# Dummy products at stage openings, and values weighted by halves of a row's tiles

## The chip, the cores and the metric

The kernel runs on one core of one Trainium2 chip. A core has five engines: TensorE (PE, matrix products, with weight loads shown apart as PEld), VectorE (DVE), ScalarE (ACT), GpSimd (POOL) and SyncE (SP, which issues DMAs). Times are device microseconds of one execution; the median of several runs counts. TensorE's clock has two levels, 1.2 and 2.4 GHz; the profile shows as the granted clock 0.50 for the lower and 1.00 for the higher.

## The reference

The input x is 4 batches of 1024 tokens of width 128. Eight layers follow each other, each added to x after a layer norm of x:

```python
x = x + attn_a0(ln(x))   # a state-space scan
x = x + ffn0(ln(x))      # linear: weight quantized to int4, bias, LoRA
x = x + attn_b0(ln(x))   # 16 query heads, one key/value head, causal
x = x + ffn0(ln(x))
x = x + attn_a1(ln(x))   # one head, causal
x = x + ffn1(ln(x))      # small attention, then 8 experts, top 2
x = x + attn_b1(ln(x))   # 16 heads of width 8, full attention
x = x + ffn1(ln(x))
```

The layer ffn1 holds two parts. The first is a small attention over the batches: position i of batch s attends to position i of the batches 0 to s, with 16 query heads and 8 key/value heads of width 8. A projection follows, added to x. The second part is a layer norm, a router (softmax over 8 experts, the two best), a table of at most 1280 tokens per expert, two matrix products with a gelu between them, and a weighted addition back to the tokens.

## The kernel before, in words

The program is a row of eight stages: scan, linear, causal attention with a shared key, linear, causal attention with one head, experts, full attention, experts. Each stage is a block in which every engine has its own written order of instructions and waits on semaphores; `end_stage` puts a barrier of all engines after each. The 4096 tokens stand as 32 tiles of 128 in SBUF (`X`); four rows of eight tiles (`NJ`) are the batches. `core.ident` is the identity in float32 and `core.identb` in bfloat16.

At its opening each stage has DVE compute the layer norm's scale and shift from statistics (some 20 short operations), then DVE and ACT write normalized tiles, while SP loads the weights. PE's first instruction waits for weights or normalized tiles; it then transposes the tiles, ACT copies the results, and PE multiplies by the weights. In the linear stage (`ffn`) PE makes three turns (`turn`), and then waits for `weff_made`, the effective weight that DVE builds in a chain of small operations; `outputs(g)` are the products, and DVE's `finish(g)` adds them to X.

The experts' stage (`experts`) works on rows 0 to 3. In it:

- `products(r)`: query times key for row r against each earlier row t, elementwise, 1024 columns an instruction (`product`, L1582). DVE makes those that are not in `POOL_PRODUCTS`; before, POOL makes all three of row 2 and one of row 3.
- `scores(r)` sums them over the head width (L1876), subtracts the largest; ACT takes exponentials; `weights(r)` on DVE divides by the sum and multiplies the values of every row t by their weights (`weighted`, L1586, 1024 columns each). For row 1 POOL makes the one with t = 0 (`POOL_VALUES`).
- PE's `turn(("C", r, c))` (L2076), c = 0 or 1, transposes the weighted values of four of the row's eight tiles and sums over t in the same products: 4(r+1) of them, each shown as two instructions. It waits for `valued_dve` and `valued_pool` of the whole row. ACT copies, PE projects (L2106), and DVE's `attended(r)` adds and takes statistics, `scale_row(r)` scales, PE turns the result (L2081) and makes the router's logits (L2112).
- `choose(r)` on DVE finds the two best experts; PE's `counts(r)` counts tokens per expert (L2123 to L2130); `slots(r)` on DVE makes the addresses; POOL's `send(r)` scatters row r's tokens to the expert tables in DRAM by 16 indirect DMAs (L1709).
- After the last send SP loads the first expert's rows, and PE begins with `rows_turned(0)` (L2176), then `hidden` (L2189) and `outputs` (L2202) for each expert.

PE's order in the middle of the stage is: router's turn and logits of row r-1, both turns C of row r, counts of row r-1, projection of row r, and then the next. DVE's order is the list of calls that the diff shows. DVE and POOL work through their lists strictly in order.

## Time and profile before

| | |
|---|---|
| median of 3 runs | 2768.92 us (2768.14 to 2771.08) |
| the profiled execution | 2771.2 us |
| its span, first to last instruction | 2769.5 us |
| mean granted TensorE clock | 0.914 |
| PE, share of the span | 83% |
| DVE | 72% |
| ACT | 53% |
| POOL | 32% |

The profile comes from one execution. Busy time is time in which an instruction of that engine ran; matrix products overlap each other, and PE's busy time is their union. Idle time is given with what released the engine (in square brackets in a timeline). The stages begin at about 0, 310, 339, 1153, 1182, 1327, 1677 and 2418 us.

### The profile page before, as it was taken

The numbers are of one execution on the slowest core, as the hardware profiler recorded it, in microseconds if no ns is written. First come the engines' busy times: TensorE is split into PE (matmuls) and PEld (weight loads), VectorE is DVE, ScalarE is ACT, GpSimd is POOL, SyncE is SP. The second block draws the span as 40 slices with busy tenths as digits, with TensorE's granted clock in tenths as the row PEclk, the third lists the DMA queues.
The fourth block names the chain that finished last, engine by engine and source line by source line (L and its number), as shares of the span: only waits on it lengthen the run. The fifth ranks groups of instructions, "written<-read, shape, count | busy, mean of one in ns | idle before, by whom it ended". The sixth has DMA issues, their size and how long they took to land. (4 is left out here: it accounts for less than half of the span.)

```text
span 2769.5 us, 40603 instructions
## 1 busy us (share of the span) xinstructions
PE 2297.8 (83%) x15191; PEld 1110.9 (40%) x15232; DVE 1988.8 (72%) x3776; ACT 1474.9 (53%) x2007; POOL 889.5 (32%) x946
## 2 busy tenths in 40 slices
PE   6887589999999999778655974999999999874695
PEld 2333344344344343446543751223222222264474
DVE  7999877677777776746683327899999999467232
ACT  6776355546456445333522221788888888652231
POOL 4666311011101101210264443660633510135444
PEclk8999789999999999899867995999999999976898
DMA  3000011011110110000212322213031130021233
GB/s 111 0 0 0 20 31 31 8 31 24 23 25 16 31 24 9 3 4 1 82 36 81 91 87 62 48 32 58 13 57 34 28 61 14 14 86 37 86 94 127
DMA packets 234915, 112.04 MB, mean 40 GB/s; under 512 B 179040, under 2 KB 219232, under 8 KB 234720
## 3 DMA queue, kind: packets, MB, share of 16 engines
q1 hardware_dynamic: 225504, 90.29, 14.2%
q0 software_dynamic: 9216, 19.15, 2.0%
q8 instruction: 122, 2.00, 0.3%
q14 instruction: 73, 0.60, 0.1%
HBM read 32.42 MB, written 35.03 MB: 24 GB/s over the span
## 5 line engine op out<-in xcount | busy, mean ns | idle before, releaser
L2664 DVE TENSOR_REDUCE full_mxh<-full_p 128x1 f32<-128x512 f32 x1024 | 622.8, 678 | 33.1 <-PE full_p L2755 33.1
L2599 ACT ACTIVATE full_PT<-full_p 128x1024 f32<-128x1024 f32 x512 | 524.2, 1024 | 132.7 <-PE full_p L2767 120.5
L2755 PE MATMUL full_p<-full_KT,full_QT 48*128 48x512 bf16 x1024 | 349.9, 396 | 20.3 <-issue 15.5
L1044 DVE TENSOR_TENSOR mqa_sums<-mqa_sums,mqa_pT 128x1024 f32<-128x1024 f32 x224 | 308.9, 1419 | 55.8 <-ACT mqa_pT L950 43.4
L950 ACT ACTIVATE mqa_pT<-mqa_pS 128x1024 f32<-128x1024 f32 x224 | 220.7, 1023 | 215.2 <-PE mqa_pS L1205 143.8
L2784 PE MATMUL full_pO<-full_PT,full_V 128*9 128x256 f32 x4096 | 317.8, 382 | 10.7 <-ACT full_OT L2581 7.7
L2767 PE MATMUL full_p<-full_QM,full_KT 64*128 64x512 bf16 x1024 | 310.5, 384 | 0.8 <-DMA full_QM<-full_Q 0.8
L1205 PE MATMUL mqa_pS<-mqa_qT,mqa_kT 128*128 128x512 f16 x1152 | 279.6, 381 | 6.9 <-ACT mqa_pT L950 5.6
L859 POOL TENSOR_TENSOR mqa_q<-mqa_qn,mqa_q 128x1024 f16<-128x1024 f32 x32 | 76.7, 2397 | 602.4 <-DVE mqa_q L1020 602.4
L1827 ACT ACTIVATE moe_QKV<-moe_ps 128x512 f32<-128x512 f32 (+1 forms) x192 | 99.3, 526 | 264.9 <-PE moe_ps L2189 263.4
L1224 PE MATMUL mqa_pO<-mqa_pT,mqa_kv 128*64 128x512 f32 x896 | 218.4, 609 | 0.0
L1727 POOL DMA_INDIRECT parts<-moe_y,moe_place x160 | 153.2, 957 | 183.5 <-DVE moe_y L2031 140.2
L1205 PEld LDWEIGHTS mqa_pS<-mqa_qT,mqa_kT 128*128 128x128 f16 x1152 | 102.5, 98 | 199.4 <-issue 73.3
L393 POOL TENSOR_TENSOR scan_dBu<-scan_Bs,scan_du 128x1024 f32<-128x1024 f32 x64 | 150.9, 2360 | 93.6 <-DVE scan_state L491 69.6
L1709 POOL DMA_INDIRECT rows_in<-moe_X,moe_slot_in x128 | 134.9, 1054 | 89.7 <-DVE moe_slot_in L1966 52.5
L491 DVE TENSOR_TENSOR_SCAN scan_state<-scan_dA,scan_dBu 128x1024 f32<-128x1024 f32 x64 | 146.4, 2287 | 17.4 <-ACT scan_dA L587 14.8
L2005 DVE TENSOR_SCALAR moe_QKV<-moe_ps,moe_ln2w,moe_ln2b 128x512 f32<-128x512 f32 (+1 forms) x48 | 32.1, 717 | 161.0 <-PE moe_ps L2176 160.9
L2202 PE MATMUL moe_ps<-moe_W,moe_QKV 128*128 128x128 f32 x1280 | 145.9, 275 | 0.0
L2202 PEld LDWEIGHTS moe_ps<-moe_W,moe_QKV 128*128 128x128 f32 x1280 | 144.7, 192 | 1.1 <-issue 1.0
L2189 PE MATMUL moe_ps<-moe_QKV,moe_W 128*128 128x512 f32 (+1 forms) x384 | 142.7, 528 | 0.0
L2767 PEld LDWEIGHTS full_p<-full_QM,full_KT 64*128 64x128 bf16 x1024 | 57.1, 94 | 210.4 <-issue 187.5
L2516 POOL TENSOR_TENSOR full_Z<-full_OS,full_osum 128x64 f32<-128x64 f32 x64 | 18.0, 302 | 370.5 <-DVE full_osum L2656 370.1
(430 smaller groups left out, 3829.2 us busy)
## 6 DMA issues: line engine op xcount, KB each, us to landing
moe_rows<-rows_in SPq DMA_DIRECT2D x32, 264.0 KB, 4.3
moe_W<-in_moe_w SPq DMA_DIRECT2D x32, 256.0 KB, 3.3
parts<-zeros SPq DMA_DIRECT2D x32, 256.0 KB, 4.2
rows_in<-zeros SPq DMA_DIRECT2D x20, 264.0 KB, 4.9
moe_HA<-parts SPq DMA_DIRECT2D x8, 512.0 KB, 6.5
moe_odd<-parts SPq DMA_DIRECT2D x8, 512.0 KB, 7.2
parts<-moe_y,moe_place POOLq DMA_INDIRECT x160, 2.2
moe_rows<-rows_in SPq DMA_DIRECT2D x16, 132.0 KB, 4.4
```

Source lines behind the costliest of these rows:

```text
L393: pool.tensor_tensor(dBu[:, n % 2, :], Bs[:, n % 2, :], du[:, b % 2, :], ALU.mult)\
L950: act.activation(exps(g, half).rearrange("p a c -> p (a c)"), pS[:, half].rearrange("p a c -> p (a c)"), ACT.Exp, scale=16.0 / UNIT ** 2). ...
L1044: dve.tensor_tensor(total, total, exps(g, half), ALU.add).then_inc(s["summed"], 1)
L1205: ins = pe.matmul(pS[:, half, c, :], kT[:, b % 2, v, bass.ts(kt, P)], qT[:, qt, HB * half + 4 * c:HB * half + 4 * c + 4, :].rearrange("p h ...
L1224: ins = pe.matmul(pO[64 * par:64 * par + 64, half, :], kv[:, b % 2, kt, DH:2 * DH], exps(g, half)[:, par, :], start=(kt == 0), stop=(kt == ...
L1727: pool.indirect_dma_start(out=ex.parts, out_offset=bass.IndirectOffsetOnAxis(ap=place[:, u, t:t + 1], axis=0), in_=y[:, u, t, :], in_offse ...
L2202: ins = pe.matmul(ps[:, 6 + m % 2, bass.ts(j, D)], hT[:, f, bass.ts(t0 + j, P)], W2[:, u, f, :], start=(f == 0), stop=(f == FC - 1))
L2599: act.activation(PT[:, j % 4, :], p2[:, 2 * (j % 2):2 * (j % 2) + 2, :].rearrange("p a c -> p (a c)"), ACT.Exp).then_inc(s["exped"], 1)
L2664: dve.tensor_reduce(mxh[:, u % 2, j // 2, 1 - j % 2, half:half + 1], bank_of(key), AX.X, ALU.max)\
L2755: pe.matmul(bank_of(key), QT[rows, b % 2, pr, bass.ts(qt, P)], KT[rows, b % 2, pr, bass.ts(half, 512)], start=True, stop=True).then_inc(s[ ...
L2767: ins = pe.matmul(p2[:, 2 * par + half, :], KT[rows, b % 2, pr, bass.ts(kt, P)], QM[rows, u % 2, bass.ts(half, 512)], start=True, stop=True)
L2784: ins = pe.matmul(pO[32 * c:32 * c + DH + 1, bass.ts(part, 256)], V1[:, b % 2, kt, 2 * pr + par, :], PT[:, (2 * kt + par) % 4, 512 * half ...
```

## The change

Three things change. PE gets dummy products: `keep_busy` multiplies the bfloat16 identity by itself, repeated to 512 columns, n times into a PSUM bank that the stage uses later. They stand at the openings of all stages but the scan (8 in the linear stage and 5 more before its wait for `weff_made`; 13, 12, 13 and 13 in the others), and 9 in the experts' stage before the first expert's rows, behind a new wait for the last send. In the experts' stage POOL makes one product of row 2 instead of three, and DVE makes the other two, in a call between `choose(0)` and `slots(0)`; DVE's products of row 3 move from behind `slots(1)` to before it. And the values are weighted by halves: all values of the row's first four tiles, then all of the last four, each half with its own signal, and PE's turn c waits for its own half.

```diff
+    def keep_busy(self, pe, bank, n):
+        moving = self.identb[:].rearrange("p (o c) -> p o c", o=1).to_broadcast([P, 4, P])
+        for _ in range(n):
+            pe.matmul(bank, self.identb[:], moving, start=True, stop=True)
...
+                core.keep_busy(pe, pY[:, 2, :], 8)
                 pe.wait_ge(s["loaded"], 16 * 3)
...
                 turn(2)
+                core.keep_busy(pe, pY[:, 2, :], 5)
                 pe.wait_ge(s["weff_made"], 1)
...
+                core.keep_busy(pe, pS[:, 1, 1, :], 13)
...
+                core.keep_busy(pe, pS[:, 1, 512:1024], 12)
                 pe.wait_ge(s["loaded"], 48)
...
-    POOL_PRODUCTS = {1: (), 2: (0, 1, 2), 3: (0,)}
+    POOL_PRODUCTS = {1: (), 2: (0,), 3: (0,)}
...
-        def weighted(eng, r, t):
+        def weighted(eng, r, t, c):
+            x = slice(c * NJ * NKV // 2, (c + 1) * NJ * NKV // 2)
...
-            return eng.tensor_tensor(heads(buffer_of(r)[:, t]), w, vals(t), ALU.mult)
+            return eng.tensor_tensor(heads(buffer_of(r)[:, t])[:, x], w[:, x], vals(t)[:, x], ALU.mult)
...
-                    for t in POOL_VALUES[r]:
-                        ins = weighted(pool, r, t)
-                    ins.then_inc(s["valued_pool"], 1)
+                    for c in range(2):
+                        for t in POOL_VALUES[r]:
+                            ins = weighted(pool, r, t, c)
+                        ins.then_inc(s["valued_pool"], 1)
...
-                    for k in range(n):
-                        if k not in POOL_VALUES[r]:
-                            ins = weighted(dve, r, k)
-                    ins.then_inc(s["valued_dve"], 1)
+                    for c in range(2):
+                        for k in range(n):
+                            if k not in POOL_VALUES[r]:
+                                ins = weighted(dve, r, k, c)
+                        ins.then_inc(s["valued_dve"], 1)
...
                 scale_row(0)
                 weights(1)
                 choose(0)
+                products(2)
                 slots(0)
                 scores(2)
                 attended(1)
                 scale_row(1)
                 weights(2)
                 choose(1)
+                products(3)
                 slots(1)
-                products(3)
                 scores(3)
...
+                core.keep_busy(pe, ps[:, 7, :], 13)
...
-                            pe.wait_ge(s["valued_dve"], r)
+                            pe.wait_ge(s["valued_dve"], 2 * (r - 1) + c + 1)
                             if POOL_VALUES[r]:
-                                pe.wait_ge(s["valued_pool"], r)
+                                pe.wait_ge(s["valued_pool"], c + 1)
...
+                pe.wait_ge(s["sent"], 16 * 2 * TILES)
+                core.keep_busy(pe, ps[:, 5, :], 9)
                 rows_turned(0)
...
+                core.keep_busy(pe, p2[:, 3, :], 13)
                 pe.wait_ge(s["loaded"], 16 * 6)
```

## Rows read from the trace of the kernel before

**Rows 1.** The page, part 4: the last chain's shares of the span by engine.
```profile
PE 7%; DVE 2%; POOL 2%; issue 1%; DMA 1%; ACT 0%; SPq 0%; POOLq 0%; DVEq 0%
```

**Rows 2.** Windows: stretch, length, busy us (instructions) of PE, PEld, DVE, ACT, POOL; PEclk, DMA.
```profile
309.59:313.76 4.17, 0.00 (x0) 0.00 (x0) 3.59 (x20) 0.20 (x1) 0.00 (x0) 0.50 0.13 35
...
1326.68:1332.55 5.87, 0.00 (x1) 0.01 (x1) 5.15 (x25) 1.23 (x4) 2.97 (x15) 0.50 0.23 51
```

**Rows 3.** Timeline, PE: start, us, engine, line, operation, tiles, shape, count, [idle before, releaser].
```profile
371.45 1.87 PE L1205 MATMUL mqa_pS<-mqa_qT,mqa_kT 128*128 128x512 f16 x4 [1.27 <-ACT mqa_kT L916]
373.54 0.63 PE L1211 MATMUL mqa_pS<-mqa_below,identb 128*128 128x512 bf16 x1 [0.22 <-issue]
```

**Rows 4.** Windows, from real work at an opening to the clock's rise.
```profile
321.75:326.27 4.52, 4.52 (x21) 4.52 (x22) 2.53 (x9) 0.60 (x1) 2.48 (x2) 0.50 0.00 0
344.96:353.57 8.61, 7.88 (x27) 6.12 (x28) 4.69 (x10) 2.80 (x5) 4.88 (x11) 0.50 0.00 1
1187.74:1193.25 5.51, 5.51 (x13) 3.11 (x14) 0.00 (x0) 1.79 (x3) 3.38 (x8) 0.50 0.01 3
...
1683.05:1691.60 8.55, 7.86 (x17) 4.76 (x18) 3.42 (x9) 5.55 (x11) 0.00 (x0) 0.50 0.00 1
2423.91:2432.29 8.38, 7.84 (x23) 6.04 (x24) 1.66 (x5) 4.66 (x10) 0.00 (x0) 0.50 1.05 376
```

**Rows 5.** Timelines of DVE (linear stage) and PE (last stage).
```profile
326.43 0.69 DVE L189 TENSOR_TENSOR X<-X,ffn_pY 128x512 f32<-128x512 f32 x1 [0.97 <-PE ffn_pY L262]
...
2426.58 3.78 PE L2096 MATMUL moe_ps<-moe_Wqkv,moe_turned_rows 128*128 128x256 f32 x8 [0.54 <-ACT moe_turned_rows L1756]
...
2433.82 3.87 PE L2096 MATMUL moe_ps<-moe_Wqkv,moe_turned_rows 128*128 128x256 f32 x16
```

**Rows 6.** Last stage, row 1: timelines of POOL, DVE and PE, and one window.
```profile
2454.99 7.06 POOL L1582 TENSOR_TENSOR moe_even<-moe_QKV 128x1024 f32<-128x1024 f32 x3 [19.64 <-ACT moe_QKV L1765]
2462.00 1.96 POOL L1586 TENSOR_TENSOR moe_odd<-moe_E,moe_QKV 128x1024 f32<-128x1024 f32 x1
...
2459.70 2.44 DVE L1924 SCALAR_TENSOR_TENSOR moe_cand<-moe_dist,moe_e 128x64 f32<-128x64 f32 x1
...
2470.95 0.23 DVE L1957 TENSOR_SCALAR moe_room<-moe_ps 128x64 f32<-128x64 f32 x1 [4.00 <-PE moe_ps L2130]
...
2464.11 6.55 PE L2076 MATMUL moe_ps<-ident,moe_odd 128*128 128x128 f32 x32 [5.04 <-POOL moe_odd L1586]
...
2464.10:2469.85 5.75, 5.74 (x27) 5.75 (x28) 2.51 (x13) 0.60 (x1) 0.00 (x0) 0.50 0.00 0
```

**Rows 7.** Timeline of DVE, first expert stage, row 1.
```profile
1363.69 3.29 DVE L1586 TENSOR_TENSOR moe_odd<-moe_E,moe_QKV 128x1024 f32<-128x1024 f32 x1
...
1376.76 0.22 DVE L1957 TENSOR_SCALAR moe_room<-moe_ps 128x64 f32<-128x64 f32 x1 [2.65 <-PE moe_ps L2130]
```

**Rows 8.** Timeline of DVE, last stage, around slots(1).
```profile
2495.24 2.94 DVE L1949 SCALAR_TENSOR_TENSOR moe_X<-moe_second,moe_X 128x8 f32<-128x8 f32 x1
2499.99 0.23 DVE L1957 TENSOR_SCALAR moe_room<-moe_ps 128x64 f32<-128x64 f32 x1 [1.81 <-PE moe_ps L2130]
...
2502.31 3.50 DVE L1582 TENSOR_TENSOR moe_odd<-moe_QKV 128x1024 f32<-128x1024 f32 x3
```

**Rows 9.** Timelines of PE, DVE and POOL, last stage, row 3's turn and after.
```profile
2526.52 9.65 PE L2076 MATMUL moe_ps<-ident,moe_odd 128*128 128x128 f32 x64 [1.49 <-DVE moe_odd L1586]
...
2538.81 1.28 DVE L1897 TENSOR_TENSOR moe_HA<-moe_HA,moe_ps 128x512 f32<-128x512 f32 x2
...
2539.06 0.96 POOL L1709 DMA_INDIRECT rows_in<-moe_X,moe_slot_in  x1 [12.98 <-DVE moe_slot_in L1966]
```

**Rows 10.** One window, and the chain of waits: from the last send to the first expert's products.
```profile
2581.19:2584.18 2.99, 0.00 (x0) 0.00 (x1) 0.00 (x0) 0.00 (x0) 0.00 (x0) 0.50 0.62 170
...
2587.03 9.80 PE moe_ps L2189 x24
...
2607.60 8.60 PE moe_ps L2189 x24
```

## Prediction

> **What bounds the kernel now.** I read the page's chain of work first: its by-engine shares reach back only to the last stage, and there PE leads, POOL's sends are next and DVE's share is as large [rows 1]. So no engine bounds the whole; each stage has to be read from the timeline. The program is a row of eight stages with a barrier after each, and the change touches two kinds of place. First, the openings. The busy times by window show PE idle from a stage's first instruction to its own first real one: 4.17 us in the first linear stage and 5.87 in the first expert stage [rows 2], and as much or a little more, up to 6.3, in the four others of that kind; the granted clock is low in all. After it PE works another 4.5 to 8.6 us at the low clock before the clock is granted in full [rows 4], and the stage hangs on that work. Second, the middle of the two expert stages. There the path goes PE, DVE, PE down to the slots of row 2 (the program's third of four), and from these POOL's 32 sends of 1.26 us run to the end of the routing. POOL waits 12.98 us for these slots [rows 9], so each microsecond by which they come earlier is one off the stage, as long as row 3's slots keep up.
>
> **Dummy products at the openings.** A cold product of 512 columns: four took 1.87 us with 0.63 for one alone, so the pace is (1.87-0.63)/3 = 0.41 us [rows 3]. Thirteen take 0.63+12x0.41 = 5.6 us, twelve 5.1, eight 3.5. They fit into idle stretches of 5.87 and 4.17 us [rows 2], so they delay nothing; the five after the third turn in a linear stage take 2.3 us, about as long as PE waits there for DVE's effective weight (0.1 is left open). Without this cover a dummy costs 0.41 us each.
>
> What they buy is the clock. Work before the rise, in the trace: an unbroken run in the linear stage lifted it after 4.52 us; with pauses it took 5.5 to 8.6 us [rows 4]. In 5.6 us of unbroken products the clock should thus rise mostly before or around the real start. PE's work in the cold stretches is 4.52 (twice), 7.88, 5.51, 7.84 and 6.9, and 7.86 us [rows 4] (the second linear stage is taken like the first, and the first expert stage has 6.9 where the last has 7.84). Full clock halves it: eight products L2096 take 3.78 us cold and sixteen 3.87 us warm [rows 5]. Half of the sum (45.0) is 22.5 us. Not all is path: ACT's copies between the products and DVE's own work hide a part. In the linear stage DVE waits just 0.97 us for the second group's product [rows 5], and something similar for the first, so 1.9 of 2.26 us counts; in the others I take three quarters. That gives 17 to 18 us if every opening ran warm throughout. It will not: the real work starts with transposes and pauses for ACT, and thin stretches let the clock fall in this trace too: the sixteen products at the warm pace [rows 5] end at 2437.7, and from 2464.10 the granted clock is 0.50 again [rows 6]. I take six tenths: 10.6 us; bounds 3 and 17.5.
>
> The Trainium skill's page "TensorE: Matmul & The Clock Gate" (Part 1) says that PE's clock drops to half rate when PE has been idle and returns only under sustained work. Taken strictly, warmth bought before the barrier's idle time would be lost at the first pause, and the openings would give near their lower bound; it is a rival below.
>
> **Dummies before the experts' rows.** They are queued behind the wait for the last send, and PE's first transposes behind them. The rows arrive 2.99 us after it [rows 10]; nine dummies cold take 3.9 us to pass (3.3 if the clock rises underway), so they delay the first transposes by 0.3 to 0.9 us. Cold costs in the trace: the first 24 products took 9.80 instead of 8.60 us [rows 10], and the transposes ahead of them, halved likewise, some 0.9 more, 2.1 in all. Of this a fast clock leaves 0.3 or so. Net 2.1-0.3-0.8 = +1.0 us a stage, 2.0 in all; bounds -1 and +3.
>
> **Expert stages, row 1.** Before, POOL makes three products for row 2 (7.06 us) and then its value product for row 1 (1.96), and PE's turn of row 1 waits for it, 5.04 us before 2464.11 [rows 6]. Now POOL has one product (7.06/3 = 2.35), then two halves: 1.0 each by half of 1.96, or 1.96 again if nothing were saved by halving; I take 1.0. The first half is there at 2454.99+2.35+1.0 = 2458.4, before PE is free at 2464.11-5.04 = 2459.1. So the turn starts 5.0 us earlier. DVE's side: its choice stalled under POOL's instruction, 2.44 us for an operation that takes 0.22 elsewhere, and again soon after, 3.6 us in all [rows 6]; that goes. Its two new products cost 2x1.17 (three took 3.50 [rows 8]) = 2.3 us, and stand in DVE's 4.0 us wait for the counts [rows 6]. DVE had done its choice 4.0 us ahead of 2470.95, at 2466.95; now at 2466.95-3.6+2.3 = 2465.65; PE's counts 2470.9-5.0 = 2465.9. The slots of row 0 come 5.0 us earlier in the last stage. In the first expert stage POOL starts later relative to DVE: DVE's value product stalls to 3.29 us, and the wait for the counts is just 2.65 us [rows 7]. DVE had ended its choice at 1376.76-2.65 = 1374.1; less some 3.0 of stalls, plus 2.3, that is 1373.4 against 1376.76, so 3.3 us there.
>
> **Row 2 and the products of row 3.** DVE's half products cost more: 0.64 each (two of 512 columns in 1.28 [rows 9]) against 1.17/2 = 0.58, or +0.4 us for six, +0.5 for eight. PE is busy with the router's products until the values are there, so row 2's halves bring nothing. DVE's three products of row 3 (3.50 us) move from behind slots(1) to before it. There DVE waited 1.81 us, after a stall of 2.94 [rows 8] in its last small operation under POOL's product. Now the three meet that product of 2.4 us instead. If both are served one after the other they end at choice + 5.9; the slots of row 1 then come some 1.8 us later than PE's counts would allow, and scores(3) starts 3.5-1.8 = 1.7 us earlier; 1.0 in the first expert stage, where the wait was shorter. Nothing waits for the later send(1): POOL is idle 12.98 us after it [rows 9].
>
> The Trainium skill's page "SBUF — State Buffer" ("SBUF: two separate sides") says that a DVE instruction with two SBUF inputs and a GpSimd instruction that reads SBUF exclude each other for a whole instruction. The stalls of rows 6 and 7 agree. By it DVE's moved products always lose POOL's 2.4 us; without it the gain would be 3.5.
>
> **Row 3's turn.** It started at 2526.52 after waiting 1.49 us for all of DVE's four value products [rows 9]. With the first halves ready at half time it starts when PE is free: -1.5 us, now PE-bound. Its 9.65 us stay. Slots of row 2: 5.0+1.7+1.5 = 8.2 us in the last stage; 3.3+1.0+1.5 = 5.8 in the first. Row 3's slots follow row 2's at the same distance as before, when POOL's sends ran on without a gap, so the gain is carried to the last send. Together 14.0 us; bounds 5 (DVE late everywhere) and 20 (no port conflict, clock up sooner in the turns).
>
> **Sum.** 10.6+2.0+14.0 = 26.6. The profiled execution took 2771.2 us round a span of 2769.5; 2771.2-26.6 = 2744.6. It stood 2.3 us above the median 2768.92, so the predicted time is 2742 us.
>
> **Rivals.** (a) The clock falls back in the openings: for it speak the pauses behind the first transposes and the rule above; against it that full clock, once had, survived similar gaps inside stages. The openings give 3: 2768.9-19 = 2750. (b) DVE becomes the bound of the expert stages: it gets 2.3 more per stage, 0.4 to 0.9 for the halves, and the port conflict; the stage gain shrinks to 2.5 each: 2768.9-5-10.6-2 = 2751. For it: waits of only 2.65 and 1.81 us to fill [rows 7, 8]. (c) More: openings warm throughout, 17.5, and experts 17: 2768.9-36.5 = 2732. (d) The dummies do not overlap: each a full 0.63 us from start to end. Then thirteen take 8.2 us, 2 us past the cover, in five openings (10), the linear stages' 8 and 5 overrun 0.9 and 1.0 twice (4), the nine 2.7 twice (5), and such a loose sequence may not lift the clock: +19+1-14 = 6 us slower, 2775. It decides once a dummy costs more than 0.5 us. Against it: the 0.41 pace of rows 3. (e) The kernel does the dummies but the clock does not rise earlier: only the 14 of the experts less 1.8 of delays, 2757.
>
> **How the numbers follow.** Forecast 0.55, (a) 0.13, (b) 0.12, (c) 0.12, (e) 0.05, (d) 0.03. The range 2728 to 2756 holds all but (d), (e) and the tails. A change of this kernel below 0.2% (5.5 us) cannot be told from none: faster 0.94, same 0.03, slower 0.03.
>
> **What would show it.** In the new profile: dummies' pace 0.41 cold, and granted 1.00 within 5.6 us after each stage's start and at PE's first real product (if not, (a) or (e)); first real PE instruction not later after the barrier than before. In the expert stages the turn of row 1 waits for nothing from POOL; DVE's choice(0) has no operation of 1.5 us or more; DVE waits under 0.7 us for counts(0); send(2) starts 5 to 9 us sooner after the stage's start, opening aside; the turn of row 3 starts right behind the router's products. The prediction is wrong if the turn of row 1 does not move, if the granted clock at the openings stays at 0.50, or if row 3's slots come after the end of send(2), which would hand the gain back.

## The result and the profile after

The changed kernel takes 2745.7 us (median of four executions, 2743.1 to 2747.1), the kernel before 2768.7 on the same chip: a ratio of 0.9911, 95% interval 0.9899 to 0.9924, or 23.0 us less. A later session gave 2747.8 (2747.3 to 2750.0) against 2771.1, 23.3 less. The forecast was 26.7 less, at 2742. So the direction, the size and the range (2728 to 2756) hold, and the sum came out some 3.5 us too large. The profiled execution took 2743.11 us round a span of 2741.2.

The page of the changed kernel: busy times by engine, the granted TensorE clock over the span in 40 slices, and the shares of the last chain.

```profile
span 2741.2 us, 40839 instructions
...
PE 2313.8 (84%) x15299; PEld 1106.8 (40%) x15340; DVE 1986.4 (72%) x3796; ACT 1474.9 (54%) x2007; POOL 873.7 (32%) x944
...
PEclk8999899999999999899867995999999999986898
...
PE 7%; DVE 2%; POOL 1%; issue 1%; DMA 1%; ACT 0%; SPq 0%; POOLq 0%; DVEq 0%; ACTq 0%
```

POOL's share of the last chain has gone from 2% to 1% [rows 1], and nothing new has come up. The page says no more than that; where the time went is read stage by stage. Windows of the changed kernel, one for each stage behind the scan (first linear, multi-query attention, second linear, single-head attention, first expert, full attention, last expert stage); columns as in [rows 2]:

```profile
309.19:336.95 27.76, 19.67 (x113) 14.12 (x113) 25.13 (x85) 10.91 (x24) 10.05 (x8) 0.81 0.02 6
336.95:1147.86 810.91, 755.55 (x4496) 328.42 (x4525) 597.20 (x907) 418.31 (x531) 106.02 (x54) 0.98 0.12 23
1147.86:1176.05 28.19, 19.99 (x113) 14.29 (x113) 25.12 (x85) 10.79 (x24) 10.04 (x8) 0.80 0.02 6
1176.05:1320.16 144.11, 118.50 (x700) 84.89 (x700) 76.88 (x215) 45.75 (x100) 10.91 (x26) 0.98 0.01 2
1320.16:1662.25 342.09, 235.51 (x1386) 188.86 (x1386) 170.00 (x530) 104.82 (x212) 151.92 (x164) 0.82 0.25 82
1662.25:2401.88 739.63, 697.12 (x6477) 201.60 (x6477) 662.67 (x1207) 576.94 (x628) 267.52 (x436) 0.96 0.21 36
2401.88:2741.20 339.32, 235.06 (x1386) 188.39 (x1386) 161.53 (x498) 104.82 (x212) 151.49 (x164) 0.82 0.28 89
```

The second number is a stage's length, from its first load to that of the next. The table sets beside it the lengths of the other profiled executions.

| stage | before | changed | without identity products (e1) | identity products alone (e2) | changed again (e11) |
|---|---|---|---|---|---|
| first linear | 29.25 | 27.76 | 29.23 | 27.81 | 27.91 |
| multi-query attention | 813.83 | 810.91 | 813.30 | 811.15 | 811.18 |
| second linear | 29.25 | 28.19 | 29.25 | 28.17 | 28.21 |
| single-head attention | 144.80 | 144.11 | 143.70 | 144.12 | 144.12 |
| first expert | 350.06 | 342.09 | 344.87 | 351.67 | 342.17 |
| full attention | 741.31 | 739.63 | 739.90 | 738.31 | 743.24 |
| last expert | 351.49 | 339.32 | 340.48 | 348.14 | 338.97 |

Two things are to be seen. The expert stages carry 20 of the 28 us between the two profiled executions. And a stage is not the same length in each execution: in the eight profiles that have thirteen products at full attention, that stage took between 738.1 and 743.2. A gain of one microsecond can be read only in marks inside a stage.

**The openings.** In the attention stages the clock rose under the products or right behind them, as forecast. Windows of the changed kernel in multi-query attention, during the thirteen products and behind them: the clock is 0.50 under them and, but for a moment, 1.00 behind; before, it came 8.6 us after the real work had begun [rows 4].

```profile
337.00:342.70 5.70, 5.70 (x13) 1.72 (x13) 5.05 (x24) 1.49 (x4) 1.46 (x3) 0.50 0.68 204
342.70:350.00 7.30, 5.79 (x30) 3.60 (x30) 5.02 (x13) 4.44 (x9) 5.27 (x12) 0.98 0.01 4
```

Thirteen in 5.70 us is a pace of 0.42 us; the forecast had 0.41. The two expert stages differ. Timeline of PE, changed kernel, at the two openings:

```profile
1320.21 2.97 PE L103 MATMUL moe_ps<-identb 128*128 128x512 bf16 x13 [2.94 <-PEq L108]
1326.07 2.14 PE L2085 MATMUL moe_ps<-ident,moe_nrm 128*128 128x128 f32 x8 [2.89 <-DVE moe_nrm L1607]
1328.75 1.65 PE L2115 MATMUL moe_ps<-moe_Wqkv,moe_turned_rows 128*128 128x256 f32 x3 [0.54 <-ACT moe_turned_rows L1771]
...
2401.93 4.27 PE L103 MATMUL moe_ps<-identb 128*128 128x512 bf16 x13 [2.58 <-PEq L108]
...
2410.67 1.99 PE L2115 MATMUL moe_ps<-moe_Wqkv,moe_turned_rows 128*128 128x256 f32 x8 [0.65 <-ACT moe_turned_rows L1771]
```

And windows: the thirteen, the hole behind them, the first eight products of Q, K and V; then the last stage's thirteen and eight.

```profile
1320.16:1323.18 3.02, 2.97 (x13) 1.20 (x13) 2.63 (x14) 0.00 (x0) 2.60 (x14) 1.00 0.31 68
1323.18:1326.07 2.89, 0.00 (x1) 0.01 (x1) 2.53 (x12) 1.23 (x4) 0.37 (x2) 0.99 0.48 140
1328.75:1332.53 3.78, 3.78 (x9) 2.96 (x10) 0.69 (x1) 0.61 (x1) 0.00 (x0) 0.50 1.05 404
2401.93:2406.20 4.27, 4.27 (x13) 1.47 (x13) 3.76 (x19) 0.00 (x0) 2.91 (x15) 0.69 0.24 50
2410.67:2412.66 1.99, 1.99 (x10) 1.73 (x11) 0.69 (x1) 0.61 (x1) 0.00 (x0) 1.00 1.00 344
```

The first expert stage begins with the clock still at 1.00 from the stage before. There an identity product takes 0.22 us and not 0.41, the thirteen are over after 2.97 us, PE stands idle for 2.89, and the clock is 0.50 when the real products come: eight in 3.78 us, as before [rows 5]. In this execution's last expert stage the clock rose under the products, and the eight took 1.99; other executions of the same opening came out otherwise (below).

**The expert stages.** Last stage, row 1, timelines of POOL, PE and DVE of the changed kernel, against [rows 6]:

```profile
2435.30 2.62 POOL L1594 TENSOR_TENSOR moe_even<-moe_QKV 128x1024 f32<-128x1024 f32 x1 [18.67 <-ACT moe_QKV L1780]
2437.88 2.09 POOL L1600 TENSOR_TENSOR moe_odd<-moe_E,moe_QKV 128x512 f32<-128x512 f32 x2
2439.70 6.61 PE L2095 MATMUL moe_ps<-ident,moe_odd 128*128 128x128 f32 x32
2439.96 0.22 DVE L1936 TENSOR_REDUCE moe_best<-moe_ps 128x8 f32<-128x64 f32 x1 [4.28 <-PE moe_ps L2131]
2446.60 0.23 DVE L1973 TENSOR_SCALAR moe_room<-moe_ps 128x64 f32<-128x64 f32 x1
```

PE's turn (L2095) has lost its 5.04 us wait for POOL; DVE's slots (L1973) have lost their 4.00 us wait. Here DVE's own work (its two products end at 2446.50) and PE's counts are done together; in the first expert stage the slots start 1.2 us behind the start of the counts, so there DVE sets them. Counted from the stage's start, the turn is at 37.8 (46.1 before) and the slots at 44.7 (52.9). The choice for row 1 and the products of row 3, against [rows 8], and row 3's turn with the sends of row 2, against [rows 9]:

```profile
2469.92 2.77 DVE L1949 TENSOR_TENSOR moe_hot<-moe_e,moe_idx 128x64 f32<-128x64 f32 x1
2470.21 2.39 POOL L1594 TENSOR_TENSOR moe_odd<-moe_QKV 128x1024 f32<-128x1024 f32 x1
2474.09 3.50 DVE L1594 TENSOR_TENSOR moe_odd<-moe_QKV 128x1024 f32<-128x1024 f32 x3
...
2499.05 9.55 PE L2095 MATMUL moe_ps<-ident,moe_odd 128*128 128x128 f32 x64
2508.92 0.23 DVE L1973 TENSOR_SCALAR moe_room<-moe_ps 128x64 f32<-128x64 f32 x1 [3.86 <-PE moe_ps L2149]
2511.47 0.95 POOL L1724 DMA_INDIRECT rows_in<-moe_X,moe_slot_in  x1 [10.25 <-DVE moe_slot_in L1982]
```

POOL's one product (2.39) still stalls DVE for its length, but it does so in a small operation of the choice (L1949, 2.77 instead of 0.22), not against DVE's own three products, which take an undisturbed 3.50. Row 3's turn has no wait left. Row 2's first send is at 109.6 us after the stage's start, 121.1 before: 11.5 us sooner, and the last send 149.4 against 160.9, so the whole of it is carried through. In the first expert stage it is 109.9 against 117.1, 7.2 sooner.

### The profile page after: what moved, and what is told of

Its sections match the earlier page's. It is cut to its first block and busy times, and to the rows that moved or that the text cites. A ratio compares the mean times of both kernels' runs of the same rounds, so it can differ in the third digit from the quotient of the medians.

```text
span 2741.2 us, 40839 instructions
## 1 busy us (share of the span) xinstructions
PE 2313.8 (84%) x15299; PEld 1106.8 (40%) x15340; DVE 1986.4 (72%) x3796; ACT 1474.9 (54%) x2007; POOL 873.7 (32%) x944
## 5 line engine op out<-in xcount | busy, mean ns | idle before, releaser
L1724 POOL DMA_INDIRECT rows_in<-moe_X,moe_slot_in x128 | 127.2, 994 | 91.3 <-DVE moe_slot_in L1982 54.1
L2022 DVE TENSOR_SCALAR moe_QKV<-moe_ps,moe_ln2w,moe_ln2b 128x512 f32<-128x512 f32 (+1 forms) x48 | 31.7, 715 | 159.8 <-PE moe_ps L2195 159.8
```

The lines of the kernel that those rows point to most:

```text
L1724: pool.indirect_dma_start(out=ex.rows_in, out_offset=bass.IndirectOffsetOnAxis(ap=slot_in[:, c, t:t + 1], axis=0), in_=X2[:, t, :], in_off ...
```

## The experiments

Each comparison with before is within one session on one chip. Marks inside a stage are times from its start; "row 0's turn" is PE's first product on row 0's V, the first mark behind the opening.

### The two halves of the change apart: e1 and e2

e1 is the changed kernel without an identity product:

```diff
-                core.keep_busy(pe, ps[:, 7, :], 13)
...
-                pe.wait_ge(s["sent"], 16 * 2 * TILES)
-                core.keep_busy(pe, ps[:, 5, :], 9)
```

(and so at the other five places).

> Leaves out every identity product of the changed kernel (and the nine's wait for the send); keeps all of the change in the expert stages. Theory (the parts are independent): from the two traces 8.9 us of the last stage's 12.2 and 6.4 to 6.8 of the first expert stage's 8.0 belong to the new order in the expert stages, so the run is 15 to 16 us faster than before, 2753, the first expert stage 6.5 and the last 9 us shorter, every other stage within 0.4 us of before. The forecast had put 14.0 on this part. Rival A (the new order needs the warm start: with the cold products of Q, K and V the stage's opening stays on the path, so the gains do not add up): each expert stage gains less than 5 us, run at 2759 or more. Rival B (the clock in the openings is worth little and the traces differ by chance): 2748 or less, other stages short as in the changed kernel.

e2 is the kernel before with them, and nothing else.

> The kernel before with the identity products alone (13, 12, 8 and 5 at openings, nine ahead of the experts' rows); the expert stages in their old order. Theory: the gains by stage seen in the changed kernel are all due to them: ffn 1.5 and 1.1, mqa 2.9, single 0.7 to 2.2, full 1.7 to 3.3, first expert stage 1.0 to 1.5, last 3.2; together 11 to 14 us, 2756. Rival A (in the old order row 1 of the last stage waits for POOL's copy, so an earlier opening is swallowed there): last stage gains under 1.5, run at 2759. Rival B (they bring nothing without the new order): other stages' gains under 0.3 each.

Measured: e1 2755.9 us against 2770.3, 14.4 less (ratio 0.9946, interval 0.9933 to 0.9960). e2 2760.6, 9.7 less (0.9968, 0.9958 to 0.9979). Together 24.1, where the whole change gives 23.0 and 23.3: the halves are independent within what can be told. e1 confirms the forecast's 14.0 for the new order, though it lies a little below the 15 to 16 expected of it, and the stages of its profile are not those expected: the first expert stage is 5.2 and the last 11.0 us shorter (6.5 and 9), and multi-query, single-head and full attention 0.5, 1.1 and 1.4 (within 0.4). e2 lies below the 11 to 14 expected of it.

By stage (the table above), the stages without expert code behave in e2 as in the changed kernel and in e1 as before, within their spread. But the first expert stage of e2 is 1.6 us longer than before. Its marks say where: row 1's turn took 6.61 us against 5.19 and row 2's 8.43 against 7.68, with the same instructions in the same order. The granted clock rose 2.9 us into row 1's turn before and 5.9 us into it in e2. Over all profiles the same turn takes 5.2 to 6.6 us, so a stage in one profile has to be read with that spread. Whether the identity products themselves move the rise to a worse place in the old order, one profile of e2 cannot say.

### The nine before the experts' rows: e3

```diff
-                pe.wait_ge(s["sent"], 16 * 2 * TILES)
-                core.keep_busy(pe, ps[:, 5, :], 9)
                 rows_turned(0)
```

> The changed kernel without the nine identity products ahead of the first expert's rows and without their wait for the send. Theory (the forecast's step: the nine cost a delay of 0.8 us and bring back 1.4 to 2.1 of cold matmuls): each expert stage is 0.6 to 1.0 us longer than in the changed kernel, the run 1.3 to 2.0 slower; first group of eight turns of rows starts 0.8 us sooner after the send and the hidden layer's 24 matmuls take 9.8 instead of 8.76. Rival (the delay eats the gain): the stages are as long as in the changed kernel within 0.2 us, or shorter.

Measured: 2746.1 us, 24.2 less than before (0.9911, 0.9897 to 0.9924), by its median no slower than the changed kernel. The marks tell more. From row 3's counts to the first turn of rows it took 28.7 and 28.8 us, against 29.6 to 29.9 in all eight profiles that have the nine and make row 2's counts behind row 3's turn: they delay the rows by 0.95 us. The first 24 products of the hidden layer take 10.08 and 9.65 us without, 8.76 with. From row 3's counts to the stage's end, the three kernels without the nine (before, e1, e3) average 216.6 and 214.0 us in the two stages, the eight with them 216.0 and 213.5. So the nine bring 0.6 and 0.5 us, some 1.0 in all, at or a little below what the theory expected (0.6 to 1.0 a stage). In the first stage no profile with the nine is as long as one without them; in the last the two sets overlap. A median cannot show it.

### Thirteen products at a warm start: e4

```diff
-                core.keep_busy(pe, ps[:, 7, :], 13)
+                core.keep_busy(pe, ps[:, 7, :], 26 if name == "moe5" else 13)
```

("moe5" is the first expert stage.)

> The changed kernel with 26 instead of 13 identity products at the opening of the first expert stage alone. Theory (the thirteen ended 2.9 us before the real work because the stage starts at a granted clock of 1.00 and each takes 0.22 us, and the clock fell in that hole): 26 take 5.8 us, the clock is still 1.00 at the first product, the first eight products of Q, K and V take 2.0 us instead of 3.78, and the first expert stage is 1.8 to 2.6 us shorter than in the changed kernel; run at 2743.5. Rival A (the fall was due anyway, set by what went before the stage): the eight stay at 3.78 and nothing changes. Rival B (26 outlast their cover): the first real product starts later than 5.9 us after the stage's start, and the gain is under 1 us or a loss.

Windows of e4 during the twenty-six and the first eight real products:

```profile
1320.90:1326.70 5.80, 5.75 (x26) 2.47 (x26) 5.05 (x25) 1.13 (x3) 2.97 (x15) 1.00 0.36 100
1329.48:1331.47 1.99, 1.99 (x10) 1.73 (x11) 0.69 (x1) 0.61 (x1) 0.00 (x0) 1.00 1.07 396
```

The theory's mechanism holds: 5.8 us of products at a granted 1.00, no hole, the eight in 1.99, row 0's turn at 16.7 us instead of 18.7 and row 1's at 37.6 instead of 39.1. The stage as a whole was only 0.5 us shorter (341.57) and not 1.8 to 2.6, since row 3's turn took 0.7 us longer and what follows row 3's counts another 0.3; the median is 2743.9, 26.4 less than before (0.9906), not to be told from the changed kernel's 23.

These runs showed something else. The last expert stage opens with the same thirteen products in the changed kernel, e2, e3 and e4, yet they took 4.27, 4.65, 4.65 and 4.47 us, and the eight real products 1.99, 3.37, 3.78 and 3.46. And e3's first expert stage, built like the changed kernel's up to that point, began at 0.50: its thirteen took 5.71 us and its eight 1.99. Timeline of PE in e3, first stage and last:

```profile
1321.77 5.71 PE L103 MATMUL moe_ps<-identb 128*128 128x512 bf16 x13 [2.94 <-PEq L108]
...
1330.31 1.99 PE L2115 MATMUL moe_ps<-moe_Wqkv,moe_turned_rows 128*128 128x256 f32 x8 [1.00 <-ACT moe_turned_rows L1771]
...
2405.53 4.65 PE L103 MATMUL moe_ps<-identb 128*128 128x512 bf16 x13 [2.58 <-PEq L108]
```

and the windows there, the second over the eight real products:

```profile
2405.50:2410.20 4.70, 4.65 (x13) 1.63 (x13) 3.98 (x20) 0.05 (x1) 2.98 (x15) 0.64 0.25 53
2414.06:2417.84 3.78, 3.78 (x9) 2.96 (x10) 0.69 (x1) 0.61 (x1) 0.00 (x0) 0.50 1.05 393
```

In e3's last stage the clock was 1.00 for part of the thirteen, they were over after 4.65 us, and behind some 1.6 us of idling and the transposes the eight came at 0.50. So the count that fits depends on the clock at the stage's start, which the program does not fix.

### The parts of the new order: e5, e6, e7

e5 gives POOL its three products back.

```diff
-    POOL_PRODUCTS = {1: (), 2: (0,), 3: (0,)}
+    POOL_PRODUCTS = {1: (), 2: (0, 1, 2), 3: (0,)}
...
                 choose(0)
-                products(2)
                 slots(0)
```

> The changed kernel with row 2's three products back on POOL (none on VectorE); halves, the earlier products of row 3 and the identity products stay. Theory (the forecast's step: POOL's three products of 7.06 us each held back POOL's half of row 1's values and, by the shared port, VectorE's choice): from the start of row 0's turn to row 1's turn 25.5 to 26.5 us instead of 20.4 to 21.0; VectorE saves its own 2.4 us for the product, so row 2's turn comes 2 to 3 us later, send(2) too; the run is 4 to 6 us slower than the changed kernel, 2750. Rival (the products cost VectorE as much as they cost on POOL, so moving them is worth little): row 1's turn 2 us later at most, the run 2747 or less.

(The 7.06 us are those of the three together, not of each.) Measured: 2753.1 us, 17.9 less than before (0.9936, 0.9922 to 0.9949); beside the changed kernel's 23 that is 5 us lost, inside the expected 4 to 6. From row 0's turn to row 1's it is 24.9 and 24.6 us, against 20.4 and 20.9; the expectation had 25.5 to 26.5. (In e3 and e4, whose first expert stage opened like e5's, the interval is 20.8 to 20.9 in both stages, and the difference 4.0 and 3.8.) Row 2's turn comes 4.4 and 2.3 us later after row 0's, where 2 to 3 was expected. Timeline of e5, last stage, POOL and DVE:

```profile
2441.92 7.67 POOL L1594 TENSOR_TENSOR moe_even<-moe_QKV 128x1024 f32<-128x1024 f32 x3 [17.44 <-ACT moe_QKV L1780]
2444.63 5.52 DVE L1600 TENSOR_TENSOR moe_odd<-moe_E,moe_QKV 128x512 f32<-128x512 f32 x2
2449.56 2.54 POOL L1600 TENSOR_TENSOR moe_odd<-moe_E,moe_QKV 128x512 f32<-128x512 f32 x2
...
2451.22 5.59 PE L2094 MATMUL moe_ps<-ident,moe_odd 128*128 128x128 f32 x32 [4.22 <-POOL moe_odd L1600]
```

PE waits for POOL again (4.22 us). And DVE's two half products, 1.29 us in the changed kernel, take 5.52: each stands behind a product of POOL's. The whole product, uncut, took 3.29 beside a busy POOL [rows 7], so cutting a DVE instruction in two beside POOL's products cost another 2.2 us here.

e6 puts DVE's products of row 3 behind slots(1) again.

```diff
                 choose(1)
-                products(3)
                 slots(1)
+                products(3)
                 scores(3)
```

> The changed kernel with VectorE's products of row 3 behind slots(1), as before. Theory (they fill the wait for the counts, and all behind them on VectorE comes sooner): slots(1) comes 1.9 to 2.5 us sooner than in the changed kernel and the sends of row 1 too, but scores(3), row 3's turn and send(2) come 1.3 to 2.0 us later, and each expert stage is that much longer; the run is 3 us slower than the changed kernel, 2749. Rival (slots(1) is what matters: the sends of row 1 free POOL sooner): send(2) is not later, stages equal or shorter.

Measured: 2746.8 us, 24.2 less than before (0.9916, 0.9902 to 0.9929): by the median no loss, so the 3 us did not show. The profile does bear out the mechanism: in e6 slots(1) starts 2.1 us sooner in the last stage (73.6 us, 75.7 in the changed kernel) and waits 1.69 us for the counts, as before [rows 8]; scores(3) starts 1.4 us later (79.5, 78.1); from row 2's turn to row 3's it is 33.0 and 33.6 us instead of 32.05 and 32.04. So the move is worth 1.0 and 1.6 us at row 3's turn, 2.6 in all, where 1.3 to 2.0 a stage was expected. The two expert stages of e6's profile are 2.6 and 0.3 us longer than the changed kernel's; the medians, whose runs spread over 4 us and more, do not show it.

e7 keeps the halves as instructions, but PE waits for both.

```diff
-                            pe.wait_ge(s["valued_dve"], 2 * (r - 1) + c + 1)
+                            pe.wait_ge(s["valued_dve"], 2 * r)
                             if POOL_VALUES[r]:
-                                pe.wait_ge(s["valued_pool"], c + 1)
+                                pe.wait_ge(s["valued_pool"], 2)
```

> The changed kernel with the halves of the values kept as instructions, but TensorE's turns waiting for both halves of a row. Theory: row 1's turn 1.0 to 1.5 us later (the second halves on POOL take 1.0 and 1.5), row 2's 0 to 1.9, and row 3's turn can no longer start right behind the router but at the end of the eight halves, 1.9 us later, with all behind it; each expert stage 1.9 to 3 us longer, the run 4 to 6 us slower than the changed kernel. Rival (the forecast: rows 2 and 3 are bound by TensorE, so halves matter for row 1 alone and are mostly repaid): each stage under 1.2 us longer.

Measured: 2752.2 us, 18.7 less than before (0.9930, 0.9917 to 0.9944), 4.3 to 4.6 slower than the changed kernel: the theory, not the forecast's weaker version. Timeline of e7, last stage, row 3 and (last lines) row 1:

```profile
2502.45 4.90 DVE L1600 TENSOR_TENSOR moe_odd<-moe_E,moe_QKV 128x512 f32<-128x512 f32 x8
...
2507.50 4.82 PE L2095 MATMUL moe_ps<-ident,moe_odd 128*128 128x128 f32 x21 [1.77 <-DVE moe_odd L1600]
...
2443.45 2.54 POOL L1600 TENSOR_TENSOR moe_odd<-moe_E,moe_QKV 128x512 f32<-128x512 f32 x2
2446.14 4.18 PE L2095 MATMUL moe_ps<-ident,moe_odd 128*128 128x128 f32 x18 [1.28 <-POOL moe_odd L1600]
```

Row 3's turn waits 1.77 us for the last half, row 1's 1.28. The intervals to row 1's turn grow by 0.8 and 1.3 us, those to row 3's by 1.6 and 1.5; row 2's by -0.2 and +0.5. That row 2's halves bring nothing was right, as far as that spread can tell. (The last stage of e7 is 5.6 us longer, but 1.5 of it stood there already at row 0's turn.)

### Other counts, and the counts between the halves: e8, e9, e10, and e11 with e12

e8 changes how many identity products there are: none in single-head attention, 20 at full attention and in the last expert stage, 26 in the first.

> The changed kernel with other numbers of identity products: 26 at the first expert stage, 20 at the last one and at full attention, none at the linear stage (the runs before showed 144.1 us for it with twelve and 143.7 or 144.8 without). Theory (thirteen at 0.22 us end before the real work when the clock rises under them, and it can fall in the hole): in the last expert stage and full attention the clock is 1.00 at the first real products, twenty end at most 1.5 us behind the first turn's data; row 0's turn at 16.7 to 17.2 us in both expert stages; the run is 0 to 3 us faster than the changed kernel, 2743. Rival (overrun): a stage that starts at 0.50 has twenty still running when the real work is ready, row 0's turn comes later than 18, and the gain of the first expert stage is given back: 2746 or more.

Measured: 2740.1 us (2739.7 to 2742.3), 30.9 less than before (0.9890, 0.9875 to 0.9905), some 7 us faster than the changed kernel. Row 0's turn of the last stage came at 16.7 us. The first expert stage now began at 0.50: 26 products ran 8.66 us, 2.7 beyond their cover, and row 0's turn was at 18.2. The rival was thus right of that stage and wrong of the run. Where the 7 us come from is only in part shown: beside the two profiles of the changed kernel, the last stage is 1.5 and 1.1 us shorter, and full attention, which spreads by 5 us from one execution to the next, 1.2 and 4.8.

e9 takes 20 in both expert stages, and moves an instruction group on PE:

```diff
                     turn(("C", r, 0))
+                    if r == 3:
+                        counts(r - 1)
                     turn(("C", r, 1))
-                    counts(r - 1)
+                    if r < 3:
+                        counts(r - 1)
```

The reason stands in the changed kernel's rows: DVE is done with the choice for row 2 and waits 3.86 us for counts that PE makes only behind the whole of row 3's turn.

> The kernel of the run before (other numbers of identity products: none in the linear stage, 20 at full attention) with 20 at both expert stages, and with row 2's counts on TensorE between the two halves of row 3's turn instead of behind both. In the changed kernel's last stage VectorE has row 2's choice done at 103.2 us after the stage's start, waits 3.86 us for the counts, and makes the slots at 107.0 to 109.3; the first half of row 3's turn ends at 102. Theory: counts at 102.2, slots(2) from 103.3, send(2) 3 to 4 us sooner; VectorE is free for row 3's attention 1.1 us sooner, slots(3) and send(3) 1.1 to 1.5 us sooner, and each expert stage that much shorter; the run is 2 to 3 us faster than e8, 2738. Rival (send(3) is bound by row 3's slots, which the turn's second half sets): send(2) 3 to 4 us sooner, send(3) not, stages equal within 0.3 us.

e10 is e9 with seven instead of nine before the rows.

> As e9, with seven identity products ahead of the experts' rows instead of nine. Theory (nine take 4.02 us where the rows need some 3, so two are too many: 0.8 to 0.95 us of delay at the first turn of rows): the first turn of rows comes 0.8 us sooner after the last counts (28.8 us instead of 29.65), the hidden layer's 24 products still take 8.76 us, each expert stage 0.5 to 0.8 us shorter than e9. Rival (the last two carry the clock up): the first 24 products take 9.6 or more and the stages are as long as in e9.

Timeline of e9, first expert stage: PE's two halves with the counts between them, DVE's slots and POOL's first sends of rows 2 and 3.

```profile
1418.75 6.05 PE L2094 MATMUL moe_ps<-ident,moe_odd 128*128 128x128 f32 x32
1424.70 0.32 PE L2148 MATMUL moe_ps<-moe_sel,moe_ones 128*128 128x56 bf16 x7
1424.88 3.82 PE L2094 MATMUL moe_ps<-ident,moe_odd 128*128 128x128 f32 x32
1425.13 0.23 DVE L1972 TENSOR_SCALAR moe_room<-moe_ps 128x64 f32<-128x64 f32 x1 [0.36 <-PE moe_ps L2148]
1427.68 0.96 POOL L1723 DMA_INDIRECT rows_in<-moe_X,moe_slot_in  x1 [6.75 <-DVE moe_slot_in L1981]
...
1450.34 0.96 POOL L1723 DMA_INDIRECT rows_in<-moe_X,moe_slot_in  x1 [2.77 <-DVE moe_slot_in L1981]
```

DVE's wait is 0.36 us (0.74 in the last stage). The first send of row 2 comes 105.8 us after the stage's start (109.9 in the changed kernel), and POOL now has a gap of 2.77 us before row 3's, so the slots of row 3 set the end. Row 3's first send comes 31.6 and 31.7 us after the start of row 3's turn, where the changed kernel has 32.0 and 32.6; its last send 50.5 and 50.7 us after it, where the changed kernel has 51.7 and 52.3. That is 1.2 and 1.6 us a stage at the last send, where 1.1 to 1.5 was expected; but row 3's slots themselves come only 0.1 and 0.5 sooner against the start of the turn, and 0.7 of the gain is that row 3's first send lasts 0.96 us and not 1.69. e9's median is 2739.6 (ratio 0.9882, interval 0.9865 to 0.9898), 31.5 less than before, which alone would not tell it from e8. e10's is 2735.8 (2734.2 to 2736.7), 35.3 less (0.9873, 0.9857 to 0.9890): its first turn of rows comes 27.8 and 27.7 us after the last counts (e9: 28.4 and 28.5), and its first 24 products still take 8.76 us, as the theory had it. That is 0.7 us a stage. The rest of the 3.8 between the medians is not shown to be due to the count; in the two profiles row 0's turn of the last stage comes at 18.3 and 16.7 us, and full attention takes 740.4 and 738.3.

e11 is the changed kernel and e12 is e10, side by side.

> The changed kernel once more, beside e12 on one chip: a further look at what its openings bring. Theory (with thirteen products the clock at the first real work is left to how the stage before ended): median 2744 to 2748; the linear stage takes 144.1 us as with none; row 0's turn in each expert stage at one of 16.7 (clock up at the products of Q, K and V), 18.0 to 18.7 or 19.5 us after the stage's start. Rival (the first profile's 18.7 and 16.9 belong to the kernel): the same two numbers again within 0.3.

> The kernel of e10 once more (no identity products in the linear stage, 20 at full attention and the expert stages, seven ahead of the experts' rows, row 2's counts between the halves of row 3's turn). Theory: 2736 to 2739, 8 to 10 us faster than the changed kernel on the same chip. Rival (e10 had the luck of its clock): 2740 or more, under 6 us faster.

Measured: 2747.8 and 2738.7 us against 2771.1: 23.3 and 32.4 less, 9.0 us apart (ratios 0.9918, interval 0.9904 to 0.9931, and 0.9887, 0.9871 to 0.9903). The better version is confirmed. In e11 row 0's turn came at 18.68 and 16.71 us, within 0.3 of the first profile's 18.7 and 16.9: here the rival holds as well as the theory. Over all eight profiles with thirteen products the last stage's turn was at 16.7 (twice), 16.9, 18.1, 18.2, 18.4 (twice) and 19.6, so those numbers do not belong to the kernel; in the first expert stage it was 16.7 twice and 18.7 five times. With twenty, seven openings gave 16.7 to 17.0 six times and 18.3 once. That does not show that twenty are better everywhere, since the clock at the start was not the same. In the first expert stage all three openings with twenty began at 0.50, and there thirteen gave 16.7 as well (e3, e5). What differs is the stage before: with twelve products in it the first expert stage began at 1.00 in six of eight profiles, without them in one of six. No run separates leaving out the twelve from adding seven here. In the last expert stage twenty gave 16.7, 16.7, 16.9 and, where it began at 1.00 and the twenty were over after 4.5 us, 18.3.

## Why the prediction was right, and where it was off

The sum had three terms: openings 10.6, nine products 2.0, expert stages 14.0. Measured they are about 7, 1.0 and 14.4, against 23.0 and 23.3 for the whole.

**Openings, mis-sized: 10.6 forecast, some 7 measured.** By the mean lengths with and without the products: linear stages 1.4 and 1.1 (forecast 1.1 each); multi-query attention 2.5 (1.8); single-head attention 0 (1.2); full attention 0.3, not to be told from nothing (1.8); row 0's turn 0.7 sooner in the first expert stage (1.6) and 1.3 in the last (1.8). Together 7.3. (From the medians the openings come out somewhat higher: e2's 9.7 less the 1.0 of the nine is 8.7, and 23.0 less e1's 14.4 and the 1.0 is 7.6.)

Two steps failed. In the expert stages, 1.4 short together, it is "thirteen take 0.63+12x0.41 = 5.6 us". It holds only where a stage begins at a granted 0.50. I had taken "the granted clock is low in all" from the kernel before. In six of the eight profiles with twelve products in single-head attention the first expert stage began at 1.00; in the five of them that have thirteen products there, these, at 0.22 us each, left a hole of 2.9 us. In single-head and full attention, 2.7 short together, the clock rose early as forecast; what failed is "in the others I take three quarters", that work saved at the opening shortens the stage. It was lost again further on. The six tenths that I took for clocks that fall back were a guess, and it should have been lower.

In single-head attention most of the lead was lost again late in the stage. Windows of the changed kernel at its opening, and late in the stage:

```profile
1176.05:1180.35 4.30, 4.25 (x12) 1.46 (x12) 3.63 (x20) 0.19 (x1) 0.50 (x2) 0.63 0.18 48
...
1288.00:1295.28 7.28, 4.77 (x32) 3.69 (x33) 5.32 (x21) 1.24 (x4) 0.00 (x0) 1.00 0.00 0
1295.28:1298.68 3.40, 3.40 (x12) 2.31 (x11) 1.38 (x5) 0.78 (x2) 0.00 (x0) 0.50 0.00 0
```

The clock rises three microseconds in, as meant, and the stage leads the kernel before by 2.2 us for three quarters of its length. Then, behind a stretch in which PE was busy 4.8 of 7.3 us, it is 0.50 for 3.4 us of solid work, and the lead is 0.6. Every profile with the twelve has the length 144.1; the six without have 143.7 to 144.8 and the same mean. In these six, where the clock rose 9 to 11 us after the stage's start and not 3, it did not fall until the last microsecond of the stage. Why the early rise should bring the late fall is open; no run took it apart.

In full attention the opening worked: its first sixteen products of Q, K and V took 5.43 us in five of the eight profiles with thirteen and 7.12 in three, against 8.34 before and 6.82 in e1, and 123 us into the stage the eight are 2.2 us ahead of the two without, on the average (1.8 forecast). Then PE waits for one transposing DMA. Timeline of the changed kernel, PE behind that wait, and one window of e11:

```profile
1788.03 0.39 PE L2789 MATMUL full_p<-full_QM,full_KT 64*128 64x512 bf16 x1 [2.32 <-DMA full_QM<-full_Q]
...
1791.56:1798.39 6.83, 6.45 (x40) 0.91 (x40) 3.87 (x6) 3.65 (x4) 6.17 (x9) 0.50 0.00 0
```

From its issue to this product it took 3.1 us in five profiles (before and e1 among them) and 4.1 to 4.8 in nine, all of them with identity products, so the lead shrinks there by 1.0 to 1.7 us. In four of the nine (e6, e9, e11, e12) the granted clock then was 0.50 for 3.4 or 6.8 us, which took another 0.9 to 2.3; and at the stage's end, behind the last product with V, it took 10.3 us where the clock stayed up to the last 1.1 us and 10.9 to 12.2 where it fell more than 5 us before the end. These three, and the lead itself, make up nearly all of the 5 us over which this stage spreads. Why the DMA lands late is open.

**Nine products, mis-sized: 2.0 forecast, 1.0 measured.** The delay is 0.95 us, just above the upper end of 0.3 to 0.9; 0.8 was taken. The 24 products gain 1.1 us (9.9 without the nine on the average, 8.76 with), about as forecast. The transposes ahead of them gain 0.5 (2.7 and 2.2 us from the first transpose to the first of the 24), where the forecast had 0.9.

**Expert stages, right in sum: 14.0 against 14.4 (e1), with errors that cancel.**

- Row 1's turn no longer waits for POOL: right, and e5 shows that it is POOL's release that does it. By the same experiment it is worth 4.0 to 4.5 and 3.7 us at the turn; from before to changed, with the halves, row 1's turn moved by 5.1 and 5.7 us against row 0's, 5.0 having been forecast.
- The choice has no operation of 1.5 us or more for row 0, and DVE does not wait for the counts (under 0.2 us in both stages): right.
- "Now the three meet that product of 2.4 us": wrong in its place. DVE's three products are not disturbed; POOL's product falls on the choice before them, as it did before the change. It cost DVE 2.6 us there (2.77 for an operation of 0.22), 2.4 having been forecast for the other place, so the gain by the move came out nearly as forecast: 1.7 and 1.0 forecast, 1.6 and 1.0 by e6.
- Row 3's turn starts right behind the router's products: right; 1.5 forecast, 1.6 and 1.5 by e7.
- Row 2's first send 8.2 and 5.8 us sooner: 11.5 and 7.2 measured from the stage's start; less what the openings had brought by row 0's turn (2.6 and 0.4) that is 8.9 and 6.8. The surplus of 0.7 and 1.0 us is within what PE's turns vary by (5.2 to 6.6 us for the same 32 products).
- Row 3's slots in time, so that the gain is carried to the end: right (the last sends come 7.2 and 11.5 us sooner).

Of the rivals, (a), the clock falling back, was right of single places but not of all: the openings gave 7 to 9 and not 3. (c), openings warm throughout, is excluded by the same number. (b) DVE as the bound: the slots of rows 0 and 1 are indeed DVE's now (no wait in front of them), but row 2's wait 3.86 us for PE, and the stages gained 14.4 and not 5. (d) is excluded by the pace of 0.42, (e) by the rise under the products.

The Trainium skill's page "TensorE: Matmul & The Clock Gate" (Part 1) says that an idle PE's clock drops and sustained work brings it back. The traces agree as to direction (0.50 behind the 2.89 us hole, 1.00 behind 5.7 us of unbroken products). The Trainium skill's page "SBUF — State Buffer" ("SBUF: two separate sides") says that a DVE instruction with two SBUF inputs and a GpSimd instruction that reads SBUF hold each other up for a whole instruction. e5's trace agrees: DVE's half products, 0.64 us each alone, took 2.76 each beside POOL's of 2.56.

## What to carry to other kernels

Filler work that keeps an engine's clock up must be counted for both paces, since the same stage began at a granted 0.50 in one execution and at 1.00 in another: thirteen products are just right at the cold pace and 3 us short at the warm one, twenty are up to 1.4 us too long at the cold pace and cost 0.2 us at row 0's turn. And each stage needs its own measurement up to its end, as a lead won at the opening was lost again in two of them. An engine that helps another should be given the piece that nobody waits for, and a product cut in halves frees its reader early only as long as no neighbour stalls each half.

## What the runs showed of the hardware beyond that

- An identity product of 128x512 bf16 took 0.42 us at a granted 0.50 and 0.22 at 1.00, from start to start (thirteen in 5.71 and in 2.97 us).
- The same instructions in the same place met different clocks in different executions. The eight products of Q, K and V of the last stage took 1.99, 3.26 to 3.67 or 3.78 us; row 1's turn of 32 took 5.19 to 6.64. A single profile of a stage with many clock changes is good to about 1.5 us, whatever its time stamps say.
- Seven identity products (3.0 to 3.2 us) before the rows did for the clock what nine (3.6 to 4.0 us) did: the 24 products behind took 8.76 us each time, and 9.5 to 10.2 with none.
- POOL's indirect sends, 0.96 us each, took 1.59 and 1.97 us while DVE made three value products of two SBUF inputs beside them (the last stage before the change, at 2488.08 and 2489.98).
